# The order of the loads in a causal attention layer: one weight load moved, keys ahead of queries, a second buffer for V

**Profiler page.** How to read it: one execution, slowest core, us unless ns; L and a number is a source line. 1 busy time by engine, 2 the same in 40 slices (tenths; PEclk the granted TensorE clock), 3 DMA queues, 4 the chain that set the end, 5 groups by cost and what they waited for, 6 DMA issues and landing times. The chain is left out here.

```text
span 1414.7 us, 24996 instructions
## 1 busy us (share of the span) xinstructions
PE 1331.1 (94%) x7554; PEld 829.2 (59%) x7554; DVE 753.4 (53%) x1444; ACT 755.5 (53%) x1021; POOL 188.5 (13%) x363
## 2 busy tenths in 40 slices
PE   6996898989898989999589999999999999999996
PEld 3664232323232323333278888888888888888885
DVE  6994072737373725241774473745738466383723
ACT  4674897989898989999422221223213122221311
POOL 3674120212130302021100000000000000000000
PEclk9997898999999999999889999999999999999998
DMA  6668534454545443330110010100101001010000
GB/s 202 227 216 245 174 100 115 98 134 95 135 108 115 122 100 93 82 102 25 53 59 2 1 45 1 33 12 0 44 0 44 0 3 42 0 44 0 12 4 17
DMA packets 78810, 102.76 MB, mean 73 GB/s; under 512 B 13728, under 2 KB 52512, under 8 KB 77344
## 3 DMA queue, kind: packets, MB, share of 16 engines
q1 hardware_dynamic: 77680, 100.75, 25.7%
q10 hardware_dynamic: 1072, 1.31, 0.3%
HBM read 68.45 MB, written 33.55 MB: 72 GB/s over the span
## 5 line engine op out<-in xcount | busy, mean ns | idle before, releaser
L968 ACT ACTIVATE probs<-psum 128x1024 f32<-128x1024 f32 (+1 forms) x576 | 507.9, 1015 | 39.5 <-PE psum L994 36.7
L1013 PE MATMUL psum<-probs,V 128*32 128x512 f32 (+3 forms) x2560 | 334.3, 554 | 0.0
L994 PEld LDWEIGHTS psum<-QT,KT 64*128 64x128 f32 x1280 | 112.9, 190 | 272.1 <-ACT probs L968 221.8
L994 PE MATMUL psum<-QT,KT 64*128 64x512 f32 (+3 forms) x1280 | 227.1, 427 | 34.2 <-DMA KT<-qk_parts 27.2
L1487 ACT ACTIVATE temp<-psum,S_scales 128x512 f32<-128x512 f32 x128 | 86.5, 688 | 293.2 <-PE psum L1413 292.0
L1413 PE MATMUL psum<-ha_s,Wr 128*128 128x512 f32 x1024 | 240.6, 396 | 0.0
L1413 PE MATMUL psum<-hb_s,Wr 128*128 128x512 f32 x1024 | 240.1, 395 | 0.0
L1413 PEld LDWEIGHTS psum<-ha_s,Wr 128*128 128x128 f32 x1024 | 193.0, 188 | 44.8
L1413 PEld LDWEIGHTS psum<-hb_s,Wr 128*128 128x128 f32 x1024 | 192.2, 188 | 44.8
L1057 DVE COPY o_sb<-psum 128x512 f32<-128x512 f32 x32 | 22.0, 688 | 279.7 <-PE psum L1013 279.7
L943 POOL TENSOR_SCALAR_AFFINE_SELECT probs<-probs 128x256 f32<-128x256 f32 (+1 forms) x288 | 111.4, 406 | 438.1 <-ACT probs L968 435.9
(11 more groups left out here) (86 smaller groups left out, 903.0 us busy)
## 6 DMA issues: line engine op xcount, KB each, us to landing
QT<-qk_parts SPq DMA_DIRECT2D x256, 64.0 KB, 2.4
KT<-qk_parts SPq DMA_DIRECT2D x256, 64.0 KB, 2.4
staged<-wffn SPq DMA_DIRECT2D x11, 1024.0 KB, 5.6
v_all<-vst SPq DMA_DIRECT2D x16, 512.0 KB, 4.1
qk_parts<-hi SPq DMA_DIRECT2D x32, 256.0 KB, 2.5
qk_parts<-lo SPq DMA_DIRECT2D x32, 256.0 KB, 2.9
V<-v_all SPq DMA_DIRECT2D x32, 256.0 KB, 3.2
X<-x SPq DMA_DIRECT2D x8, 512.0 KB, 7.6
```

The costliest lines, as they stand in the source:

```text
L968: nc.scalar.activation(probs[i % NPB][:, 0:n], p_s[i % NSB][:, 0:n], ACT.Exp).then_inc(probs_ready, 1)
L994: ins = pe.matmul(p_s[i % NSB][:, n * QW + c:n * QW + c + w], KT[rows, h // 2, kb * P:(kb + 1) * P], QT[rows, h // 2, qt * QW + q0:qt * QW ...
L1013: ins = pe.matmul(p_o[order % 2][h * STRIP:(h + 1) * STRIP, q0:q0 + w], V[:, kb, h, :], probs[i % NPB][:, n * QW + c:n * QW + c + w], star ...
```

**Timings so far.**

| what | value |
|---|---|
| median of 3 runs | 1419.06 us (1414.59 to 1419.23) |
| the profiled execution: its time | 1416.54 us |
| its span | 1414.7 us |
| exponentials (L968), 576 of them | first at 135.17 us, last at 684.6 us; 507.9 us busy; 39.5 us idle before them, 36.7 of it on scores (L994) |
| ACT idle before exponentials, boundary of units 0 and 1, 1 and 2, 2 and 3, 3 and 4, 4 and 5 | 9.01, 4.75, 4.63, 4.60, 5.63 us |
| the same, units 5 and 6, 6 and 7 | no gap but the 0.35 us that each unit has in its last groups |
| ACT idle in unit 0 at the group that first needs piece 0 | 2.97 us, until 160.98 us |
| the SP transfer it needs: last issue of piece 0's keys | 154.60 us, for 3.69 us |
| ACT waiting for a V store before it writes `vst` (L471) | 10.3 us in 2 waits |
| VectorE copies the output of round 2 (L1057), units 0 and 5 | 208.94 and 556.86 us |
| from issue to landing, keys or queries | 2.4 us |
| granted TensorE clock | 0.97 mean; 0.83 at 500 to 520 us, 1.00 at 550 to 570 us |

**Reference program.**

```python
q, k, v = x @ Wq, x @ Wk, x @ Wv           # per head: (2, 16, 2048, 16)
q, k = rope(rmsnorm(q, q_norm_w)), rope(rmsnorm(k, k_norm_w))
attn = softmax(q @ k.T / sqrt(16) + causal)  # causal: -inf above the diagonal
out = (attn @ v) @ Wo
x = x + layernorm(out)                      # x was layernormed before the projections
x = x + layernorm(ffn(layernorm(x)))        # ffn: weights of 256x1024 and 1024x1024
```

**Modification.** The second weight load of a unit (chunk `2u + 2`) is issued after the last round's output store and no longer after the second round's. For every piece the 8 key transfers are issued ahead of the 8 query transfers. `vst`, the V buffer of the first stage, exists twice, alternating by piece, each with semaphores of its own. The rounding to `hi` of the very last tile comes on ACT after the third exponential of unit 0, no longer after the second.

```diff
--- before.py
+++ after.py
@@ -296,7 +296,7 @@
     rc = low("rc", [P, 2, 2 * D])
     rd = low("rd", [P, 2, 2 * D])
     assert low.at <= low_end
-    vst = high("vst", [P, 2, H // QH, 2, QH * STRIP])
+    vst = [high(f"vst{i}", [P, 2, H // QH, 2, QH * STRIP]) for i in range(2)]
     C = high("C", [P, TPB, HD // 2])
     S = high("S", [P, TPB, HD // 2])
     nw = high("nw", [P, 2, HD])
@@ -342,7 +342,7 @@
     hi_ready = sem("hi_ready")
     lo_ready = sem("lo_ready")
     parts_out = [sem(f"parts_out{i}") for i in range(2)]
-    v_out = [sem(f"v_out{i}") for i in range(2)]
+    v_out = [[sem(f"v_out{i}{s}") for s in range(2)] for i in range(2)]
     g.parts_out, g.v_out = parts_out, v_out
     NTILE = NPIECE * TG
     half = HD // 2
@@ -373,10 +373,10 @@
         def store_v(it, s):
             keys = piece_of(it) * KPQ + 2 * s
             units = slice(batch_of(it) * H // QH, (batch_of(it) + 1) * H // QH)
-            wait(sp, v_out[s], it * 16)
+            wait(sp, v_out[it % 2][s], it // 2 * 16)
             sp.wait_ge(v_ready, at(it, TG, 2 * s + 2))
             sp.dma_start(v_all[units].rearrange("u p k e -> p u k e")[:, :, keys:keys + 2],
-                         vst[:, s]).then_inc(v_out[s], 16)
+                         vst[it % 2][:, s]).then_inc(v_out[it % 2][s], 16)
 
         def store_parts(it, s):
             keys = piece_of(it) * KPQ + 2 * s
@@ -391,7 +391,7 @@
         def load(it):
 
             sp.wait_ge(parts_out[1], (it + 1) * 64)
-            sp.wait_ge(v_out[1], (it + 1) * 16)
+            sp.wait_ge(v_out[it % 2][1], (it // 2 + 1) * 16)
             load_pair_piece(sp, qk_parts, g.QT, g.KT, 0, piece_of(it), g.kq_in[piece_of(it)])
             load_v_piece(sp, v_all, g.V, 0, piece_of(it), g.v_in[piece_of(it)])
 
@@ -403,7 +403,7 @@
             store_v(it, 1)
             store_parts(it, 1)
         sp.wait_ge(parts_out[0], NPIECE * 64)
-        sp.wait_ge(v_out[0], NPIECE * 16)
+        sp.wait_ge(v_out[(NPIECE - 1) % 2][0], NPIECE // 2 * 16)
         load(NPIECE - 1)
 
     def gpsimd(pool):
@@ -414,7 +414,8 @@
         pool.wait_ge(ident_ready, 1)
         pool.affine_select(out=ident[:], in_=ident[:], compare_op=ALU.not_equal, fill=1.0, base=0,
                            pattern=[[-1, P]], channel_multiplier=1).then_inc(ident_ready, 1)
-        pool.memset(vst[:], 1.0).then_inc(pads_ready, 1)
+        for buf in vst:
+            pool.memset(buf[:], 1.0).then_inc(pads_ready, 1)
 
         for n in range(NTILE):
             s = n % 2
@@ -453,7 +454,7 @@
             nc.scalar.copy(xnT[:, s], p_tp[s]).then_inc(xnT_ready, 1)
 
         act.wait_ge(eps_ready, 3)
-        act.wait_ge(pads_ready, 1)
+        act.wait_ge(pads_ready, 2)
         group_std(0)
         put_xn(0)
         put_xn(1)
@@ -467,8 +468,8 @@
             act.wait_ge(qkv_ready, n + 1)
             wait(act, ms_ready, n - 1)
             nc.scalar.activation(sq[:, s, :], p_qk[s], ACT.Square).then_inc(sq_ready, 1)
-            wait(act, v_out[j // 2], it * 16)
-            nc.scalar.copy(vst[:, j // 2, :, s].rearrange("p u (h e) -> p u h e", e=STRIP)[:, :, :, 0:HD],
+            wait(act, v_out[it % 2][j // 2], it // 2 * 16)
+            nc.scalar.copy(vst[it % 2][:, j // 2, :, s].rearrange("p u (h e) -> p u h e", e=STRIP)[:, :, :, 0:HD],
                            p_v[s].rearrange("p (u h e) -> p u h e", h=QH, e=HD)).then_inc(v_ready, 1)
             if n == 0:
                 group_std(1)
@@ -640,7 +641,7 @@
 def load_pair_piece(sp, qk_parts, QT, KT, u, piece, landed):
 
     b, quad = u // (H // QH), u % (H // QH)
-    for side, rows in ((0, (0, 0, 1, 1)), (1, (0, 1, 0, 1))):
+    for side, rows in ((1, (0, 1, 0, 1)), (0, (0, 0, 1, 1))):
         for half in range(2):
             for r, part in enumerate(rows):
                 src = qk_parts[part, side, b].rearrange("(q n f d) t -> q f d n t", n=PAIRS, f=2, d=HD)[
@@ -915,8 +916,10 @@
                 if not last:
                     load_qk(u, piece)
                 store_o(u, i, not last)
-                if i < chunks:
-                    load_weights(2 * u + i + 1)
+                if i == 0 and chunks > 0:
+                    load_weights(2 * u + 1)
+                if i == NQT - 1 and chunks > 1:
+                    load_weights(2 * u + 2)
         with sp.Fori(0, W_CHUNKS // 2) as u:
             body(u, 2, False)
         with sp.Fori(W_CHUNKS // 2, NU - 1) as u:
@@ -967,8 +970,8 @@
                 act.wait_ge(probs_used, at(u, NGR, i + 1))
                 nc.scalar.activation(probs[i % NPB][:, 0:n], p_s[i % NSB][:, 0:n],
                                      ACT.Exp).then_inc(probs_ready, 1)
-                if first and i < 2:
-                    prepared.put_hi(act, prepared.n - 2 + i)
+                if first and i in (0, 2):
+                    prepared.put_hi(act, prepared.n - 2 + i // 2)
         body(0, True)
         with act.Fori(1, NU) as u:
             body(u, False)
```

**After the run.** Faster: a run takes 0.93% less time than it did.

| what | before | after |
|---|---|---|
| median | 1416.11 us (1414.59 to 1419.23, 5 runs) | 1402.53 us (1401.12 to 1407.05, 5 runs) |
| ratio | | 0.9907, 95% interval 0.9882 to 0.9932 |
| span of the profiled execution | 1414.7 us | 1400.8 us |
| ACT idle on scores before the exponentials | 36.7 us | 23.6 us |
| ACT idle at the five boundaries with weights | 9.01, 4.75, 4.63, 4.60, 5.63 us: 28.6 | 2.44, 2.83, 1.90, 2.82, 1.89 us: 11.9 |

The "mark" is the short gap of about 0.35 us that ACT has near the end of every unit. I use it as the zero of a boundary: it stands at 202.46 us in unit 0 and at 482.34 us in unit 4 of the kernel before. Rounds are counted from 0, so "round 2" is the third of a unit's four; piece 1 is loaded ahead of its output and piece 0 behind it.

What follows compares the result with a forecast made beforehand. Attention was taken as bound by ACT's exponentials while scores arrive. Gains of 4 x 2.7 + 6 = 17 us at five boundaries, other parts about nothing, gave 1402 us, between 1391 and 1411.

Steps and rivals of the forecast that it cites:

- The main cause: At boundaries with weights: with the weight load moved, piece 1's transfers start some 7 us sooner and the first gap goes.
- Piece 0 gains only part: At boundaries with weights: piece 0's load, behind round 2's store, lands about 25.1 us after the mark, not 27.7.
- The sum: Over the five boundaries with weights: about 2.7 us gained at each of four, about 6 at the first, 17 us.
- The 6 for the first boundary: At the first boundary with weights, called the worst: about 6 us of its delay goes.
- The term that was mis-sized: Key order, second V buffer and later rounding: worth about nothing; unit 0 begins sooner but waits at 161 us for piece 0.
- The way to the other side: At unit ends: moved weight load meets V load and output stores, stalling V products 2 us in five units; about 1428 us.

**Why the prediction was right.**

**The forecast.** I had said 1402 us, down 17 from 1419.06. The kernel takes 1402.53 us. The kernel before, timed beside it, takes 1416.11 us, so the gain is 13.6 us, 3.4 less than forecast. That the time itself came out within 1 us is luck: the median of the kernel before came out 2.9 us lower with more runs, which made up for most of it. The mechanism held, and so did the sizes at the boundaries.

**The main cause.** SP issues its transfers in order. In the kernel before, the second weight load of a unit waited for VectorE to finish rounding the chunk before it, and the 16 transfers of the next unit's piece 1 (queries and keys 512 to 1023) stood behind that wait. They started 7.6 us after the mark, the 0.35 us gap that ACT has near the end of every unit; with the load moved behind the last round's store they start 0.9 us after it. ACT then no longer starves at the first need of piece 1, at any of the five boundaries. With the move alone the kernel took 1401.84 us against 1419.08 before (ratio 0.9876, interval 0.9853 to 0.9899). With the load left in its old place but freed of its wait by a second buffer it took 1400.48 us (0.9872, 0.9848 to 0.9896), though the megabyte was still ahead of piece 1. So the wait was the cause and not the traffic. The Trainium skill, page "DMA: Bandwidth & Descriptors", section "Anatomy of one DMA — SWDGE (gpsimd) path", says that the DMA engines themselves never wait on semaphores and that such a wait is held on the issuing sequencer. These traces agree for SP's queue: 56.5 us of SP waiting for the rounding before, 26.8 after the change, none with the second buffer.

**Piece 0 gains only part.** I had said that piece 0's load stays bound to the output of the unit's third round, which VectorE makes only after it has rounded weights, and would land about 25.1 us after the mark and not 27.7. The 27.7 was the start of the products on TensorE that need the piece (510.06 - 482.34); in the changed kernel they start 24.8 us after the mark (496.11 - 471.35). The copy of that output comes 6.5 us after the mark in both kernels (488.83 - 482.34 and 477.83 - 471.35), where I had read 6.7. With the rounding of the second chunk moved behind the last round's output, piece 0's transfers start 13.3 us after the mark at the first boundary and not 15.3, the gaps vanish at all five boundaries and the kernel takes 1387.83 us (0.9781 of the kernel before, 0.9760 to 0.9801). So the cause of the remaining gaps is VectorE's order, and not SP's rate of issue.

**The sum.** Forecast at the boundaries were about 6 us at the first and 2.7 at each of four others, 17 in all. The gaps fell from 9.01 to 2.44 us at the first (6.6) and from 19.6 to 9.4 at the other four (10.2): 28.6 - 11.9 = 16.7 us. The four are less alike than the one figure says: 1.9, 2.7, 1.8 and 3.7 us. The 6 for the first boundary had no working behind it.

**The term that was mis-sized.** I had given the other parts, keys ahead of queries, the second V buffer and the later last rounding, a worth of about nothing. None of them shows a gain, but they are not free: alone they took 1422.96 us against 1419.08 (1.0028, 1.0016 to 1.0040), so the three together cost about 4 us. With them alone the gaps at the five boundaries do not fall (30.3 us against 28.6). In the first stage the wait for a V store (two waits, 10.3 us) is gone, but in its stead ACT stands 3.67 and 5.63 us before a rounding to `hi` until stores of the parts have landed, and the first exponential starts at 134.92 us against 135.17.

The traces show where a part of the cost arises. In the three kernels with these parts the issues of piece 0's load for unit 0 start 17.4 to 17.7 us after the first exponential; in the three without them it is 15.8 to 15.9. So the exponentials begin sooner against the load, as I had said, and the wait for piece 0 grows. But the longer wait has a price that I had left out. TensorE idles 5.10 to 5.69 us before piece 0's first products, against 1.80 to 3.43 us without the parts, and its granted clock from 162 to 166 us is then 0.50 (1.2 GHz), against 0.85 to 1.00. From piece 0's first exponential to the mark ACT takes 42.1 to 42.6 us, against 40.6 to 41.5. Which of the three parts brings this, and what makes up the rest of the 4 us, was not tried. GpSimd fills two V buffers with ones at the start, 3.55 us against 1.80. That SP starts the first load of keys and queries at 96.46 us in the changed kernel and at 95.67 in the kernel before is no sign of it: with the moved load alone, where the first stage is the old one, it starts at 96.88.

**The account of the span.** In the changed kernel unit 0 reaches its mark 2.4 us later (204.84 against 202.46), and a gap at the boundary of units 6 and 7 is 0.3 us longer (0.97 against 0.67). The 16.7 us less these make 14.0. The last exponential starts 14.9 us earlier (669.73 against 684.65); 0.6 of the other 0.9 is the shorter busy time of the exponentials (507.3 against 507.9). About 1 us is lost again behind attention, most of it where ACT waits for the feed-forward network's second group of products (2.46 us against 1.60), and the span is 13.9 us shorter. The profiled executions are single ones, so the last microsecond of this account says nothing of the change.

**The way to the other side.** I had named a collision at the end of the unit, worth 2 us in each of five units: the moved weight load with the V load and the output stores. It did not come. At the boundary of units 4 and 5 the weights are issued last (497.26 us, 2.8 us after the V load), and no gap appears behind them.

**What to carry to other kernels.**

In an engine that issues transfers in order, look at each wait ahead of a load that someone needs soon: the cost is what stands behind the wait, not the load that waits. A load whose buffer is released by slow background work belongs behind the urgent ones, or wants a second buffer. Then ask who releases the stores ahead of the next urgent load: here background work on VectorE, put ahead of an output in the same way, held about as much again. Without it the kernel takes 1387.83 us and not 1402.53; each was timed beside its own runs of the kernel before (ratios of 0.9781 and 0.9907), and the spans of their profiled executions differ by 13.6 us.

**What the runs showed that I had not expected.**

The same gap on TensorE may or may not be followed by slow matrix products. Here are the products on TensorE right after the gap at piece 0, in the changed kernel and then in the kernel with the moved load alone (start, duration, instructions merged by kind):

```profile
496.11 0.73 PE L997 MATMUL psum<-QT,KT 64*128 64x512 f32 x4 [2.56 <-DMA QT<-qk_parts]
496.77 1.06 PE L1016 MATMUL psum<-probs,V 128*32 128x512 f32 x8
497.76 0.73 PE L997 MATMUL psum<-QT,KT 64*128 64x512 f32 x4
```

```profile
500.49 1.22 PE L996 MATMUL psum<-QT,KT 64*128 64x512 f32 x4 [2.60 <-DMA KT<-qk_parts]
501.64 1.93 PE L1015 MATMUL psum<-probs,V 128*32 128x512 f32 x8
503.50 1.22 PE L996 MATMUL psum<-QT,KT 64*128 64x512 f32 x4
```

TensorE idled 2.56 us in one and 2.60 us in the other, both waiting for piece 0. In the first the granted clock stayed at 1.00, which is 2.4 GHz, from 493 to 510 us, and four score products take 0.73 us. In the second they take 1.22 us and the clock is 0.72 in the mean from 498 to 510 us, which mixes that level with 1.2 GHz. At the low level the products of two groups take 1.22 + 1.93 us, and two exponentials only 1.94, so ACT starves again: gaps of 1.08 and 0.79 us follow the first one of 2.24, where the changed kernel has none behind its 1.89. The execution profiled here, with the moved load alone, is the longest of that kernel's runs, 1408.28 us where the shortest is 1399.07. All its gaps at the five boundaries with weights sum to 19.8 us, against 11.9 in the changed kernel. That this explains the spread of single runs is likely and was not tried. The Trainium skill, page "TensorE: Matmul & The Clock Gate", section "What's actually happening", says that the clock has these two levels and that the chip's look at activity is not tied to the kernel's start. The two traces agree with that as far as equal idle times came out at different levels.

SP's own time is large beside the transfers: the 16 issues for one piece take 7.4 us (3.73 + 3.67), and a transfer lands in the median 2.3 us after its issue. The Trainium skill, page "DMA: Bandwidth & Descriptors", section "Issuing engines are not separate DMA queues", calls the time of the sequencer "usually small relative to the DMA itself". The trace agrees for one of these 64 KB transfers (0.46 us of issue against 2.3), but not for the 16 in a row.
